# Rows placed per sequence in a three-plus-one split, tiles loaded one by one, combination in eight hands

## The edit

The sets become three sequences (55 tiles) and one (23 tiles); tiles and bodies stay 78 and 13. The table gets a fixed region for each expert and set, 272 places of 128 rows instead of 78 tiles without gaps, so a sequence's rows can be placed before the later ones are counted; each sequence's rows are ranked and placed in its own turn and scattered in the next, 16 transfers a turn. A list says where each of the 78 tiles lies; SP reads it and loads tile by tile. The table is cleared by 17 larger transfers during attention. x + s * g of layer 0 is added by VectorE instead of GpSimd. Ten late scatters lie in the first seven bodies. The combination has eight hands over four buffers: four in the last two bodies, four at the end; ScalarE (even hands, and all in the bodies) or GpSimd (hands 5 and 7) multiplies the first choice, VectorE multiplies the second and adds. The diff is cut; definitions that are only renamed are left out.

```diff
-SETS, SET = 2, BATCH // 2
-SLOTS = (SET * 2 * T + EXPERTS * (P - 1)) // P
+TB = T // P
+FIRST = BATCH - 1
+SEQS = [range(FIRST), range(FIRST, BATCH)]
+SLOTS = [(len(s) * 2 * T + EXPERTS * (P - 1)) // P for s in SEQS]
+ROOM = [len(s) * TB for s in SEQS]
+START = [0, EXPERTS * (ROOM[0] + 1)]
+PLACES = START[1] + EXPERTS * (ROOM[1] + 1)
 ROW = C + 1
 BODY = 6
 TRIO = BODY // 2
-BODIES = SETS * SLOTS // BODY
+BODIES = sum(SLOTS) // BODY
 SOON = 3
+BLANK = 16
...
+            blanks = PLACES // BLANK
+            blank = m.slots.rearrange("(a p r) c -> a p r c", p=P, r=BLANK)
+
+            def clear(a):
+                sp.dma_start(blank[ds(a, 1)].rearrange("a p r c -> (a p) r c"), bcast(zeros, 1, BLANK)).then_inc(slots_blank, 16)
+
             sp.wait_ge(zero_made, 1)
-            blank = m.slots.rearrange("(a p r) c -> a p r c", p=P, r=TRIO)
-            for a in range(SETS * SLOTS // TRIO):
-                sp.dma_start(blank[a], bcast(zeros, 1, TRIO)).then_inc(slots_blank, 16)
             with sp.Fori(0, ITER - 1) as it:
                 for slot in range(2):
                     sp.wait_ge(s_made[NU - 1][1], 2 * it + slot + 1)
                     sp.dma_start(qk_slot[slot], m.qk[:, ds((2 * it + slot + 2) * 2 * T, 2 * T)]).then_inc(qk_staged[slot], 16)
+                    clear(2 * it + slot)
+            for a in range(2 * (ITER - 1), blanks):
+                clear(a)
             for slot in range(2):
                 sp.wait_ge(qk_staged[slot], 16 * ITER)
-            sp.wait_ge(slots_blank, 16 * SETS * SLOTS // TRIO)
+            sp.wait_ge(slots_blank, 16 * blanks)
...
-def load_tiles(sp, m, b, i):
-
-    src = m.slots.rearrange("(n j p) c -> n p j c", j=TRIO, p=P)[ds(2 * b + i, 1)]
-    return sp.dma_start(m.x_pairs[i].rearrange("p (j c) -> p j c", c=ROW), src.rearrange("a p j c -> (a p) j c"))
+ROUTE_STEPS = 16
+LIST_STEPS = 8
+
+
+def load_tile(sp, m, s, t):
+
+    place = sp.value_load(m.tile_place[0:1, ds(t, 1)], min_val=0, max_val=PLACES - 1)
+    src = m.slots.rearrange("(n p) c -> n p c", p=P)[ds(place, 1)].rearrange("a p c -> (a p) c")
+    return sp.dma_start(m.x_pairs[s // TRIO][:, s % TRIO * ROW:(s % TRIO + 1) * ROW], src)
...
-            sp.wait_ge(scattered, 16 * 2 * TS)
-            for i in range(2):
-                load_tiles(sp, m, 0, i).then_inc(x_loaded, 16)
-            sp.wait_ge(x_loaded, 16 * 2)
+            sp.wait_ge(scattered, 16 * 2 * FIRST * TB)
+            sp.wait_ge(lists_made, 4)
+            for s in range(BODY):
+                load_tile(sp, m, s, s).then_inc(x_loaded, 16)
+            sp.wait_ge(x_loaded, 16 * BODY)
...
+                dve.wait_ge(gated, u + 1)
+                nc.vector.tensor_tensor(batch(m.x, u), batch(m.x, u), prod, ALU.add).then_inc(x1_made, 1)
...
+            def place_pairs(u):
+
+                dve.wait_ge(rank_made, u + 1)
+                then(nc.vector.tensor_tensor(grid(place), grid(ps_b[:, 512:512 + LG]), bcast(reached, 1, TB), ALU.add), u, 12)
+                nc.vector.tensor_tensor(reached, reached, ps_b[:, 512 + LG:512 + LG + EXPERTS], ALU.add)
+                nc.vector.tensor_tensor(hot1, hot1, place, ALU.mult)
+                then(nc.vector.tensor_tensor(hot2, hot2, place, ALU.mult), u, 13)
+                nc.vector.tensor_reduce(slot1, grid(hot1), AX.X, ALU.add)
+                then(nc.vector.tensor_reduce(slot2, grid(hot2), AX.X, ALU.add), u, 14)
+                for c, slot in enumerate((slot1, slot2)):
+                    ins = nc.vector.tensor_scalar(m.slot_index[u][c], slot, 0.0, None, ALU.add)
+                ins.then_inc(index_made, 1)
+
+            def list_tiles(g):
+
+                def next(ins, n):
+                    ins.then_inc(listed[n], 1)
+                    dve.wait_ge(listed[n], g + 1)
+
+                n, at = SLOTS[g], sum(SLOTS[:g])
                 by8 = lambda x: x.rearrange("p (a b) -> p a b", b=EXPERTS)
+                sel = by8(tile_sel[:, 0:n * EXPERTS])
+                next(nc.vector.tensor_tensor(n_tiles, reached, start[g], ALU.subtract), 0)
+                if g == 0:
+                    nc.vector.tensor_copy(reached, start[1])
+                next(nc.vector.tensor_scalar(n_tiles, n_tiles, P / 2 - 0.5, 1.0 / P, ALU.add, ALU.mult), 6)
+                next(nc.vector.tensor_scalar(n_tiles, n_tiles, ROUND_MAGIC, ROUND_MAGIC, ALU.add, ALU.subtract), 1)
+                nc.vector.tensor_scalar(unused, n_tiles, -1.0, float(ROOM[g]), ALU.mult, ALU.add)
+                next(nc.vector.tensor_tensor(by8(lead), by8(earlier), bcast(n_tiles, 1, EXPERTS), ALU.mult), 2)
+                next(nc.vector.tensor_reduce(first, by8(lead), AX.X, ALU.add), 3)
+                next(nc.vector.tensor_tensor(end, first, n_tiles, ALU.add), 4)
+                next(nc.vector.tensor_tensor(sel, by8(tile_nof[:, 0:n * EXPERTS]), bcast(end, 1, n), ALU.is_ge), 5)
+                next(nc.vector.tensor_reduce(tile_exp[:, at:at + n], sel, AX.X, ALU.add), 7)
+                nc.vector.tensor_tensor(sel, sel, bcast(unused, 1, n), ALU.mult).then_inc(lists_made, 1)
+                dve.wait_ge(lists_made, 4 * g + 1)
+                nc.vector.tensor_reduce(shift_sum[:, 0:n], sel, AX.X, ALU.add).then_inc(lists_made, 1)
+                dve.wait_ge(lists_made, 4 * g + 2)
+                nc.vector.scalar_tensor_tensor(out=m.tile_place[:, at:at + n], in0=shift_sum[:, 0:n], scalar=float(START[g]),
+                                               in1=by8(tile_nof[:, 0:n * EXPERTS])[:, :, 0], op0=ALU.add,
+                                               op1=ALU.add).then_inc(lists_made, 2)
...
                 norm_sums(u, 3)
+                place_pairs(u)
                 norm_qk(u, 3)
                 if heads:
                     turn_heads(u + 2)
-                if u % SET == SET - 1:
-                    place_pairs(u // SET)
+                if u == FIRST - 1:
+                    list_tiles(0)
                 if not tokens:
                     mask_kv(u)
 
             run(dve, turn)
+            list_tiles(1)
             spell_bodies()
...
-            def add_x(u):
-                pool.wait_ge(gated, u + 1)
-                nc.gpsimd.tensor_tensor(batch(m.x, u), batch(m.x, u), prod, ALU.add).then_inc(x1_made, 1)
-
-            def scatter(n, end):
-
-                pool.wait_ge(row_copied, 16 * SET)
-                pool.wait_ge(index_made, 1)
+            def scatter(u, part):
+
+                pool.wait_ge(nsum_made[part], u + 2)
+                pool.wait_ge(row_copied, 16 * (u + 1))
+                pool.wait_ge(index_made, u + 1)
                 pool.sem_inc(scatter_go, 1)
-                scatter_rows(pool, m, [(t, c) for t in range(TS) for c in range(2)][n:end], scattered)
+                pairs = [(u * TB + j, c) for j in range(TB) for c in range(2)]
+                scatter_rows(pool, m, pairs[part * len(pairs) // PARTS:(part + 1) * len(pairs) // PARTS], scattered)
...
             def turn(u, heads=True, tokens=True, result=True):
-                if tokens:
-                    add_x(u + 1)
                 if heads:
                     normalise_heads(u + 2)
-
-                if u == SET - 1:
-                    scatter(0, NOW)
-                if u == SET:
-                    scatter(NOW, 2 * TS)
+                if u >= 1:
+                    for part in range(PARTS):
+                        scatter(u - 1, part)
 
             normalise_heads(1)
-            add_x(0)
             pool.wait_ge(row_marked, 2)
             run(pool, turn)
 
             pool.wait_ge(row_copied, 16 * BATCH)
-            pool.wait_ge(index_made, SETS)
+            pool.wait_ge(index_made, BATCH)
             pool.sem_inc(scatter_go, 1)
-            scatter_rows(pool, m, [(t, c) for t in range(TS, TS + SOON) for c in range(2)], soon_scattered)
-            pool.wait_ge(scattered, 16 * 2 * TS)
+            scatter_rows(pool, m, [(t, c) for t in range(FIRST * TB, FIRST * TB + SOON) for c in range(2)], soon_scattered)
...
-        HANDS = SET * T // P // TT
-        READY = -(-SLOTS // SB) + 1
-        EARLY = 5
+        HANDS, LINE = TILES // TT, 4
+        AMID = 2
+        EARLY = 7
...
+                    for s in range(TRIO * i, TRIO * i + TRIO):
+                        load_tile(sp, m, s, BODY * (b + 1) + s).then_inc(x_loaded[i], 16)
...
+            CROSS = SLOTS[0] // BODY
             load_next(0)
+            with sp.Fori(1, CROSS - 1) as b:
                 load_next(b)
+            load_next(CROSS - 1, wait_rows=True)
+            load_next(CROSS)
+            for i in range(2):
+                sp.wait_ge(y_sent[i], 16 * TRIO * ((-(-SLOTS[0] // TRIO) + 1 - i) // 2))
+            load_y(0), load_y(1)
+            load_next(CROSS + 1)
+            load_y(2), load_y(3)
+            for b in range(CROSS + 2, BODIES - 1):
                 load_next(b)
+            load_y(4), load_y(5)
+            store(0), store(1)
             for i in range(2):
                 sp.wait_ge(y_sent[i], 16 * TRIO * BODIES)
```

(236 more changed lines are left out.)

96 lines of the change are left out of this document (24 added, 72 removed).

## The program it belongs to

```python
def _L1_ffn_ref(hidden_states, wg, w1, w3, w2):
    x = hidden_states.reshape(-1, H)
    probs = softmax(x @ wg.T)
    topk_w, topk_idx = top_k(probs, 2)
    topk_w = topk_w / sum(topk_w)
    expert_w = sum(one_hot(topk_idx, 8) * topk_w[..., None], axis=1)
    h1 = einsum('th,eih->tei', x, w1)
    h3 = einsum('th,eih->tei', x, w3)
    y = einsum('tei,ehi->teh', silu(h1) * h3, w2)
    return einsum('te,teh->th', expert_w, y)
...
xn = layernorm(x)
s = L1_attn(xn)              # linear attention of 16 heads
g = silu(L1_ffn(xn))
x = x + s * g
```

## Baseline

| what | value |
|---|---|
| time, median of 3 (lowest, highest) | 804.5 us (801.74, 805.57) |
| profiled execution: time, span | 805.11 us, 803.4 us |
| busy: PE, DVE, ACT, POOL | 634.3, 553.1, 491.5, 357.3 us |
| linear phase | about 480 to 591 us of the span |
| expert phase | about 591 us to the end |
| DMA issues that clear the table | 26 of 193.5 KB |
| DMA issues of expert tiles | 26 of 193.5 KB, 2.7 us to landing |

### Profiler output for the unedited kernel

The page is one execution under the profiler, slowest core; times in us unless marked ns, Lnnn a source line. Parts: engine busy times, 40 slices in busy tenths (PEclk is TensorE's granted clock), DMA queues, the critical chain, the costliest instruction groups (busy, mean ns, idle before and its releaser), DMA issues. The chain is left out here.

```text
span 803.4 us, 14328 instructions
## 1 busy us (share of the span) xinstructions
PE 634.3 (79%) x4379; PEld 334.9 (42%) x4380; DVE 553.1 (69%) x1372; ACT 491.5 (61%) x859; POOL 357.3 (44%) x512
## 2 busy tenths in 40 slices
PE   4557647999999999999999637987669877997920
PEld 3445542333333333333333235765546544654510
DVE  4999946879797979797977646674625443586734
ACT  2267876999999999999999423343334333444330
POOL 0233443444444444444443222237727776666653
PEclk9789966999999999999999957776869999999965
DMA  7000009900000000000000040012212222334241
GB/s 186 14 26 13 27 1 183 152 30 28 26 26 26 26 26 26 26 26 26 26 27 2 1 164 20 27 43 73 73 40 76 76 67 74 97 93 132 60 136 52
DMA packets 52994, 45.32 MB, mean 56 GB/s; under 512 B 5952, under 2 KB 47232, under 8 KB 52704
## 3 DMA queue, kind: packets, MB, share of 16 engines
q1 hardware_dynamic: 47232, 35.00, 17.5%
q0 software_dynamic: 4544, 9.35, 3.4%
q10 hardware_dynamic: 1184, 0.56, 0.3%
HBM read 15.72 MB, written 16.59 MB: 40 GB/s over the span
## 5 line engine op out<-in xcount | busy, mean ns | idle before, releaser
L710 ACT ACTIVATE attend_prob<-attend_ring 128x1024 f32<-128x1024 f32 (+1 forms) x320 | 280.0, 951 | 16.3 <-PE attend_ring L852 14.2
L657 POOL TENSOR_SCALAR_AFFINE_SELECT attend_prob<-attend_prob 128x256 f32<-128x256 f32 x256 | 117.4, 483 | 145.8 <-ACT attend_prob L710 145.2
L872 PE MATMUL attend_ps_o<-attend_prob,attend_v_slot 128*32 128x512 f32 (+3 forms) x1536 | 157.4, 498 | 0.0
L852 PE MATMUL attend_ring<-attend_qk_slot 32*128 32x512 f16 (+3 forms) x768 | 93.2, 335 | 16.1 <-ACT attend_prob L710 8.8
L1621 POOL DMA_INDIRECT expert_outputs<-expert_y_out,expert_goal_now x78 | 77.2, 989 | 54.1 <-issue 20.7
L1807 PE MATMUL expert_ps_h<-w,expert_x_t 128*128 x156 | 89.6, 658 | 0.5 <-ACT expert_x_t L1741 0.5
L1754 ACT ACTIVATE expert_tanh<-expert_ps_h 128x256 f32<-128x256 f32 x78 | 30.0, 385 | 96.0 <-PE expert_ps_h L1807 96.0
L852 PEld LDWEIGHTS attend_ring<-attend_qk_slot 32*128 32x128 f16 x768 | 25.8, 91 | 131.0 <-ACT attend_prob L710 45.5
L940 POOL DMA_INDIRECT slots<-rows,slot_index x64 | 61.6, 962 | 34.1 <-issue 34.1
L1829 PE MATMUL expert_ps_y<-w,expert_hidden_t 128*128 x312 | 53.8, 297 | 14.5 <-DVE expert_y_out L1679 13.5
L1663 DVE SCALAR_TENSOR_TENSOR expert_silu<-expert_tanh,expert_ps_h 128x256 f32<-128x256 f32 x78 | 32.7, 419 | 42.6 <-ACT expert_tanh L1754 42.4
(11 more groups left out here) (234 smaller groups left out, 1236.7 us busy)
## 6 DMA issues: line engine op xcount, KB each, us to landing
attend_qk_slot<-qk_parts SPq DMA_DIRECT2D x16, 512.0 KB, 2.9
slots<-attend_zeros SPq DMA_DIRECT2D x26, 193.5 KB, 10.5
x_pairs<-slots SPq DMA_DIRECT2D x26, 193.5 KB, 2.7
expert_y_in<-expert_outputs SPq DMA_DIRECT2D x8, 512.0 KB, 5.0
xn_all<-project_xn SPq DMA_DIRECT2D x8, 256.0 KB, 2.3
w<-w_laid SPq DMA_DIRECT2D x1, 2048.0 KB, 7.8
rows<-rows SPq DMA_DIRECT2D x4, 512.0 KB, 3.6
out<-expert_result SPq DMA_DIRECT2D x8, 256.0 KB, 2.3
```

Source lines behind the costliest of these rows:

```text
L657: ins = nc.gpsimd.affine_select(out=edge, in_=edge, compare_op=ALU.is_ge, fill=0.0, base=0, pattern=[[0, 2], [1, P]], channel_multiplier=-1)
L710: nc.scalar.activation(probs(k, pair)[:, :, 0:width], scores[:, :, 0:width], ACT.Exp, scale=HD ** -0.5).then_inc(exp_made[u][pair], 1)
L852: ins = nc.tensor.matmul(dst[:, s * QC + at:s * QC + at + cols], qk_slot[slot][rows, T + j * P:T + (j + 1) * P], qk_slot[slot][rows, qc * ...
L872: ins = nc.tensor.matmul(ps_o[RB * s:RB * (s + 1), off:QC], v4[slot][:, j, s], probs(k, s // 2)[:, s % 2, at:at + cols], start=j == 0, sto ...
```

## Forecast, written ahead of the run

GpSimd's indirect transfers were taken to pace the first five expert bodies, then TensorE at 10.8 us a body once the scatters are gone. Sum: 804.5 - 19 + 1 - 8 - 3 = 775 us, range 760 to 795.

## Measured

Run time went down by 2.3%.

The changed kernel took 785.8 us (median), the kernel before 803.7 us on the same chips. The ratio is 0.9771, with a 95% interval of 0.9749 to 0.9792: 2.3% faster, about 18 us, inside the range given, and 11 us short of the forecast gain of 29.

The account below looks back on a forecast made before the run.

Parts of the forecast that it names:

- The mechanism: Expert phase: 16 of 26 late scatters leave bodies that GpSimd paces for linear turns where it idles; 19 us gained.
- First bodies: First bodies of the expert phase: 16 scatters at 1.26 us, 20 us, taken out; 19 us counted as gained.
- The step: First bodies: GpSimd's 7.4 transfers a body, about 9.4 us and two short gaps, stay just under TensorE's 10.8 us.
- Start of the expert phase: End of linear phase: ten scatters after 571.33 end about 585, hidden by ScalarE's copy; small VectorE operations lose 1 us.
- Combination in the bodies: Hands inside bodies wait less for stores but press VectorE in the last two bodies; 3 us gained.
- Tail, from the last send to the end: Two of four last hands load early and run while last sends land, choice multiplications shared; 8 us gained.
- Single tile loads, the feared way to slower: SyncE's three reads and loads a half body exceed 7 us; at 2 us a read, 50 us lost, 825 us; slower 0.09.
- Larger clearing: Attention: 3.5 times as much cleared memory, taken to hide under attention; listed as unseen, no size given.

## Review

### Why the prediction was right in direction and its gain too large

The prediction was 775 us, between 760 and 795, from 804.5; the kernel went from 803.7 to 785.8 us. It gained 18 us of the 29 forecast. The mechanism held, one term of the sum was badly mis-sized, and two were somewhat too large.

**The main cause.** The gain comes from 16 indirect scatters that no longer stand in bodies (of six tiles each) which GpSimd paced. Before, six sends and about five scatters a body, 1.26 us apart, and twice a body a gap of 1.0 us instead of 0.3 for a small copy of the goals, made bodies 2 to 5 of the expert phase 14.8 to 16.7 us long. Bodies 0 and 1, while GpSimd's arrears were still building up, took 9.8 and 10.9 us. After, bodies 2 to 5 take 11.2 us, TensorE's own pace, and from the start of body 0 to the start of body 6 it is 65.6 us instead of 83.0. With only the split into sets put back to two and two, and the tile lists, single loads and eight hands kept, the same stretch took 82.7 us again and the kernel 800.3 us; the changed kernel takes 785.8 and the kernel before 803.7. TensorE's clock is no rival for this: the granted clock before was 0.89 in bodies 3 and 4, but 1.00 in body 5, which was the longest with 16.7 us.

**First bodies: forecast -19, measured -17.3.** The step held: GpSimd's start-to-start spacing times its transfers a body, against TensorE's time for six tiles. TensorE's body was taken as 10.8 us from a stretch with 100 matmuls in 20 us; it is 11.2. Over four or five bodies that has the size of the missing 1.7 us, but no run separates it.

**Start of the expert phase: forecast +1, measured +6.3. This is the term that was mis-sized.** The prediction counted ten scatters behind the last norm sum of the linear phase (571.3) and so ended at 585. But each group of four scatters waits for a norm sum of the turn; these started at 560.7, 566.2, 569.3 and 571.5, and four scatters take 5.1 us. After the first sum GpSimd therefore hardly waited for another: it issued 16 + 6 scatters in one run from 562.2, 22 x 1.27 = 28 us, to 590.3. With the wait for the norm sums taken out, the run began at 553.9, the expert phase began 7.3 us earlier, body 0 started 1.1 us before that of the kernel before, and the kernel took 776.7 us. The price of a transfer was right; the length of the queue behind the first wait was not counted.

**Combination in the bodies: forecast -3, measured -8.4 from body 6 to body 12 and +5.2 from there to the last send, together -3.2.** Both signs were foreseen, neither size was; that the sum came out so close is luck. Before, the four bodies with one hand (four token tiles) each took 12.7 to 15.2 us; one reason can be read from the kernel before, where GpSimd's two operations of a hand stood beside a copy of three words in VectorE:

```profile
717.95 1.28 POOL L1631 TENSOR_TENSOR expert_result<-expert_result,x 128x512 f32<-128x512 f32 x1
...
718.23 2.02 DVE L1671 TENSOR_TENSOR expert_goal<-x_pairs,expert_spare_row 128x3 uint32 x1
...
719.17 1.05 POOL L1627 TENSOR_TENSOR expert_y_in<-expert_y_in,expert_weight 128x512 f32<-128x512 f32 x1
```

The copy (the row of VectorE, DVE) took 2.02 us; in the same kernel at 713.49, with no such GpSimd work, it took 0.16. After, bodies 8 and 9 have no hand and take 11.1 us, and ScalarE does the weighing in bodies 11 and 12. Two hands each still stretch body 11 to 13.7 us and the last body to its last send by 5.2 us. Moving two of GpSimd's sums behind the last sends made that stretch 3.2 us shorter and the tail 2.3 us longer, and the kernel took 786.0 us, the same. How much of the 8.4 us is the drawn-out copy and how much is waiting for stores was not separated.

**Tail, from the last send to the end: forecast -8, measured -6.1.** Two hands do run while the last sends land, as forecast, but GpSimd weighs hands 5 and 7 only after the sums of earlier hands, and VectorE waits 4.45 us for the first of these. With two and two sequences, where all four hands have to wait for the last send, the tail took 33.3 us, as before the change (33.0): the early loads are what shortens it.

**Single tile loads, the feared way to slower.** The prediction named them as the strongest way to 825 us, at an assumed 2 us for each register read. By the waits of the profile they cost nearly nothing; no run took them back alone. The chain after shows the tightest place, behind a wait for sends and two output loads:

```profile
710.48 2.27 DMA expert_outputs<-expert_y_out,expert_goal_now
712.76 0.39 SPq L1599
...
715.06 0.36 SPq L947
...
716.18 0.36 SPq L947
...
717.31 2.61 DMA x_pairs<-slots
719.97 0.33 PE expert_ps_x L1815
```

Register read and issue on SyncE (SP) together are 1.12 us a tile, so three tiles and the landing of 2.6 us make 6 us from the first register read, under the 7 us of four tile steps. Here, where SyncE had come late, TensorE waited 0.65 us; other bodies show no such wait.

**Larger clearing.** The 17 transfers of 1,032 KB stand beside attention, and the linear phase's first matmuls start at 466.64 us instead of 466.32, its last norm sum at 571.47 instead of 571.33. If they cost anything, it is 0.3 us. No run cleared the old way with the rest kept.

**What stays open.** The body-by-body cost of late scatters under a light overload: ten of them in three bodies instead of seven made one body 2.6 us longer and the time 787.3 us, not distinguishable from 785.8. The buffers of finished tiles were full only in the body after these three; at which load in between the time begins to suffer was not sought. Nor does any run give the time of the kernel before with 16 of its late scatters left out and nothing else changed: a run meant for it gave no time. And with the wait for the norm sums gone, what sets the start of the expert phase next was not tested.

### What to carry to other kernels

Price work on a queueing engine by start-to-start spacing times the number that stand in a stretch, and compare it with what the pacing engine needs for that stretch; here work below that line was free, and work above it cost nearly in full once the buffers were full (16 scatters, 20 us of spacing, 17.3 us of time). When such work is moved, count the whole queue at its new place from the first item that may start, not only the items behind the last event. A wait that paces low-priority work (here a norm sum) deserves a trial without it: it cost 7 us by the profiles and 9 us by the medians here.

### What the runs showed of the hardware

A VectorE instruction on SBUF operands can be held while GpSimd's elementwise operations run beside it, even over two of them in a row. An add-and-multiply of 128x512 took 3.63 us beside two GpSimd sums of 2.49 us together and 0.68 us without them, and a copy of three words (the larger of two SBUF inputs) took 2.02 us beside two GpSimd operations instead of 0.16. The Trainium skill, "SBUF — State Buffer", section "SBUF: two separate sides", says that VectorE (with two SBUF inputs, against a GpSimd operation that reads SBUF) and GpSimd arbitrate for one pair of ports, which the one that starts first holds for its whole instruction while the other fully blocks. These traces agree in the blocking: the long VectorE instruction ended at 752.52, 0.55 us after the second sum (749.48 + 2.49 = 751.97), and the copy at 720.25, 0.03 us after GpSimd's second operation. They do not settle who is first: the copy's record starts after GpSimd's, but that of the long instruction (748.89) starts 0.59 us before the sums. GpSimd's indirect transfers did not do the same to VectorE's small operations: the place and list operations, 0.16 to 0.40 us each, ran beside the scatters at the end of the linear phase. These transfers start 1.26 to 1.27 us apart when nothing else holds them. SyncE's loads with an address from a register were 1.12 us apart.
